# Attention's output product on split, rounded operands for three of four groups

**Profile.** How to read it: one execution, slowest core, us unless ns; L and a number is a source line. 1 busy time by engine, 2 the same in 40 slices (tenths; PEclk the granted TensorE clock), 3 DMA queues, 4 the chain that set the end, 5 groups by cost and what they waited for, 6 DMA issues and landing times.

```text
span 362.6 us, 5696 instructions
## 1 busy us (share of the span) xinstructions
PE 339.6 (94%) x2085; PEld 289.1 (80%) x2085; DVE 251.3 (69%) x405; ACT 183.6 (51%) x439; POOL 180.8 (50%) x146
## 2 busy tenths in 40 slices
PE   7998999999999999999999999999868887999996
PEld 7898999999878777777776666798767675889962
DVE  2838454657679777867884464594999999758940
ACT  4443534334376775476558563246899677030000
POOL 1564477579036761996599087860044677100000
PEclk9999999999989999999999999999986999999999
DMA  7833401200085469789958989991007000075000
GB/s 259 284 86 125 148 8 60 64 0 2 10 290 116 133 169 307 196 165 274 339 152 211 335 301 293 316 388 60 0 7 228 1 0 2 0 249 216 2 0 29
DMA packets 26253, 52.79 MB, mean 146 GB/s; under 512 B 3025, under 2 KB 18513, under 8 KB 25714
## 3 DMA queue, kind: packets, MB, share of 16 engines
q1 hardware_dynamic: 23920, 47.84, 42.6%
q10 hardware_dynamic: 2306, 4.59, 3.9%
HBM read 52.16 MB, written 0.26 MB: 145 GB/s over the span
## 4 chain that ended last, share of the span: by engine, by line
PE 73%; DVE 14%; issue 4%; ACT 3%; DMA 2%; POOL 2%; POOLq 1%; SPq 0%; DVEq 0%; ACTq 0%
PE bank L1017 16%; PE bank L1019 15%; PE bank L1018 15%; PE bank L1333 7%; DVE dBu L944 7%; PE bank L1053 4%; PE bank L1078 4%; PE bank L1314 3%; PE bank L1042 2%; DMA w_raw<-in_wv 2%; DVE dBu L951 2%; PE bank L1301 2%; DVE u_c L890 1%; POOL dBu L494 1%; PE bank L1203 1%
## 5 line engine op out<-in xcount | busy, mean ns | idle before, releaser
L867 DVE TENSOR_TENSOR PL<-bank,PH 128x512 fp32r<-128x512 f32 x68 | 46.5, 687 | 24.5 <-ACT bank L583 21.1
L582 ACT ACTIVATE PH<-bank 128x512 fp32r<-128x512 f32 x68 | 40.7, 599 | 42.6 <-PE bank L1019 42.3
L798 DVE TENSOR_REDUCE part_max<-bank 128x2 f32<-128x512 f32 (+1 forms) x72 | 44.0, 655 | 3.6 <-PE bank L1053 3.3
L494 POOL TENSOR_TENSOR dBu<-B_b,du 128x2048 f32<-128x2048 f32 x6 | 27.1, 4525 | 38.4 <-DVE dBu L951 38.4
L1301 PE MATMUL bank<-dBu,ident 128*128 128x128 f32 x256 | 35.1, 302 | 8.4 <-DVE dBu L951 8.3
L1301 PEld LDWEIGHTS bank<-dBu,ident 128*128 128x128 f32 x256 | 33.6, 215 | 9.6 <-DVE dBu L951 9.2
L583 ACT ACTIVATE bank<-bank 128x512 f32<-128x512 f32 x68 | 40.3, 593 | 0.0
L671 ACT ACTIVATE bank<-delta,a_par 128x127 f32<-128x127 f32 x112 | 33.1, 351 | 8.0 <-DVE dBu L944 8.0
L456 POOL TENSOR_SCALAR HH<-c_raw 128x1024 fp32r<-128x1024 f32 x7 | 19.6, 2796 | 33.6 <-PE bank L1019 21.6
L944 DVE TENSOR_TENSOR_SCAN dBu<-bank,dBu 128x1024 f32<-128x1024 f32 x14 | 31.3, 2272 | 0.0
L1017 PE MATMUL bank<-PH,VH 128*97 128x512 f32 (+1 forms) x70 | 30.0, 429 | 0.0
(11 more groups left out here) (178 smaller groups left out, 793.9 us busy)
## 6 DMA issues: line engine op xcount, KB each, us to landing
c_raw<-in_ctx SPq DMA_DIRECT2D x8, 512.0 KB, 4.8
w_gate<-in_gate_w SPq DMA_DIRECT2D x4, 896.0 KB, 6.3
w_up<-in_up_w SPq DMA_DIRECT2D x4, 896.0 KB, 10.1
w_raw<-in_wq SPq DMA_DIRECT2D x4, 768.0 KB, 5.2
WO<-in_wo SPq DMA_DIRECT2D x4, 768.0 KB, 10.5
w_dn<-in_down_w SPq DMA_DIRECT2D x3, 768.0 KB, 8.2
w_inu<-in_w_in ACTq DMA_DIRECT2D x1, 2048.0 KB, 14.0
w_out<-in_w_out SPq DMA_DIRECT2D x2, 768.0 KB, 7.1
```

What stands on the lines that cost most here:

```text
L494: pool.tensor_tensor(dBu[i % 3][:], B_b[:], du[:, i:i + 1, :].to_broadcast([P, N, T]), ALU.mult).then_inc(q["dBu_pool"], 1)
L582: act.activation(PH[s % NP][:], scores[s % 3][:, :], ACT.Exp, scale=SCALE)
L798: last = dve.tensor_reduce(part_max[:, 2 * m:2 * m + 2, j], bk[:, 0:2 * w].rearrange("p (g t) -> p g t", g=2), AX_X, ALU.max)
L867: dve.tensor_tensor(PL[s % NP][:], scores[s % 3][:, :], PH[s % NP][:].bitcast(F32), ALU.subtract).then_inc(q["pl_ok"], 1)
```

**Starting point.**

| what | value |
|---|---|
| median of 3 runs | 364.77 us (363.99 to 364.85) |
| profiled execution: its own time | 364.43 us |
| profiled execution: span | 362.6 us |
| TensorE matmuls busy | 339.6 us (94%) |
| VectorE, ScalarE, GpSimd busy | 251.3, 183.6, 180.8 us |
| chain that ended last, TensorE's share | 73% |
| stretch 133 to 163 us: TensorE, VectorE, ScalarE, GpSimd busy | 29.85, 23.01, 18.14, 19.48 of 30.00 us |
| granted TensorE clock, mean of the span | 0.981 |
| loads of `WO` from the sync queue, issue to landing | 4 of 768 KB, median 10.5 us |

**Task.**

```python
scores = jnp.einsum('bkgqd,bksd->bkgqs', q, k) * scale
attn = jax.nn.softmax(scores.astype(jnp.float32), axis=-1).astype(q.dtype)
out = jnp.einsum('bkgqs,bksd->bkgqd', attn, v)
out = out.reshape(b, H, q_len, HD).transpose(0, 2, 1, 3).reshape(b, q_len, H * HD)
return out @ Wo.T
...
x = x + _L0_xattn_ref(_layernorm(x, axis=-1), ctx_4096, L0_xattn_Wq, L0_xattn_Wk, L0_xattn_Wv, L0_xattn_Wo)
x = x + _L0_attn_ref(...)
x = x + _L0_ffn_ref(...)
```

**Change tried.**

`WO` becomes one float32 buffer. For groups 0 to 2 ScalarE copies it to rounded high parts `WOH`, one of four slices in each of steps 1, 2, 4 and 5 of the next group, and also copies the attention output to `o_high`. GpSimd subtracts these to get the low parts `WOL` (which lie in the place of `WO`) and `o_low` (in the place of `o_raw`), ahead of the first weight piece of each new group. The output product of groups 0 to 2 becomes three passes on the rounded parts; group 3 stays plain. The first load of `WO` stands ahead of the feed-forward weights in the sync queue, and the later three are issued by ScalarE at step 12 of each group. The names of the semaphores are left out.

```diff
--- before.py
+++ after.py
@@ -24,6 +24,7 @@
 KT = S // P
 NT = KV * KT
 LAG = 4
+HIGH = (1, 2, 4, 5)
 NP = LAG + 1
 DI = 1024
 DT = DI // P
@@ -127,12 +128,17 @@
         att.at += 3 * G * T * 4
         PH = [att.put(f"PH{i}", [P, G * T], F32R) for i in range(NP)]
         PL = [att.put(f"PL{i}", [P, G * T], F32R) for i in range(NP)]
-        WO = [att.put(f"WO{i}", [HD, G, D]) for i in range(2)]
+        WOH = att.put("WOH", [HD, G, D], F32R)
+        wo_at = att.at
+        WO = att.put("WO", [HD, G, D])
+        WOL = at(wo_at, "WOL", [HD, G, D], F32R)
         rows_at = att.at
         w_gate3 = att.put("w_gate3", [P, I])
         w_up3 = att.put("w_up3", [P, I])
         o_raw_at = att.at
         o_raw = att.put("o_raw", [HK, G * T])
+        o_low = at(o_raw_at, "o_low", [HD, G * T], F32R)
+        o_high = att.put("o_high", [HD, G * T], F32R)
 
 
         ZB = D * 4
...
@@ -386,14 +392,13 @@
                     load(dst[:, 0:n], src[g:g + 1, c * n:(c + 1) * n].to_broadcast([P, n]), f"zs_in{slots[unit]}")
                 unit += 1
 
+            load(WO[:], A["wo"][:, 0:G, :], "wo_in")
             load(w_gate3[:].bitcast(I32), A["gate_w"][:, KD - 1, :], "wgate_in")
             load_unit()
             load_unit()
             load(w_up3[:].bitcast(I32), A["up_w"][:, KD - 1, :], "wup_in")
             while unit < FIRST:
                 load_unit()
-            load(WO[0][:], A["wo"][:, 0:G, :], "wo_in0")
-            load(WO[1][:], A["wo"][:, G:2 * G, :], "wo_in1")
 
             for h in range(KV):
                 sp_q.wait_ge(q["head_done"], h + 1)
@@ -414,9 +419,6 @@
                 load(w_dn[:, lo:min(hi, IT - 1), :].bitcast(I32), A["down_w"][:, lo:min(hi, IT - 1), :], "wdn_in")
                 if hi == IT:
                     load(w_dnx[:].bitcast(I32), A["down_w"][:, IT - 1:IT, :], "wdn_in")
-                if h + 2 < KV:
-                    sp_q.wait_ge(*projected(h))
-                    load(WO[h % 2][:], A["wo"][:, (h + 2) * G:(h + 3) * G, :], f"wo_in{h % 2}")
             sp_q.wait_ge(*projected(KV - 1))
             load(w_out[2][:], A["w_out"][:, 6:DT, :], "wout_in")
             load_unit()
@@ -478,9 +480,21 @@
                 pool.wait_ge(q["deq_cast"], u + 1)
                 pool.tensor_tensor(w, w, scales_at(u)[:, 0:n], ALU.mult).then_inc(q["deq_pool"], 1)
 
+            def split_wo(h):
+
+                for half in range(2):
+                    g = slice(2 * half, 2 * half + 2)
+                    pool.wait_ge(q["wo_high"], G * h + 2 * half + 2)
+                    pool.tensor_tensor(WOL[:, g, :], WO[:, g, :], WOH[:, g, :].bitcast(F32),
+                                       ALU.subtract).then_inc(q["wo_low"], 1)
+                pool.wait_ge(q["oh_ok"], h + 1)
+                pool.tensor_tensor(o_low[:], o_raw[0:HD, :], o_high[:].bitcast(F32), ALU.subtract).then_inc(q["ol_ok"], 1)
+
             for u in range(by_pool):
                 if u == QUIET:
                     pool.wait_ge(q["xn_ok"], 4)
+                if u > 0 and owner[u] > owner[u - 1]:
+                    split_wo(owner[u])
                 dequantise(u)
             pool.wait_ge(q["head_done"], KV)
             for i in range(DT):
@@ -587,6 +601,9 @@
                     if hd >= 1:
                         act.wait_ge(*projected(hd - 1))
                     act.activation(o_raw[:], banks[2][0:HK, :], ACT.Copy).then_inc(q["o_raw_ok"], 1)
+                    if hd < KV - 1:
+                        act.wait_ge(q["o_raw_ok"], hd + 1)
+                        act.activation(o_high[:], o_raw[0:HD, :], ACT.Copy).then_inc(q["oh_ok"], 1)
                     if hd == KV - 1:
                         act.wait_ge(q["head_done"], KV)
                     if hd == KV - 2:
@@ -597,6 +614,13 @@
                                                (w_ing1[0][:], A["w_in"][:, :, DI * 6 // 4:DI * 7 // 4], "wing_late"),
                                                (w_ing1[1][:], A["w_in"][:, :, DI * 7 // 4:2 * DI], "wing_late")):
                             act.dma_start(dst, src).then_inc(q[done], 16)
+                if h >= 1 and s < NT and t in HIGH:
+                    act.wait_ge(q["wo_in"], 16 * h)
+                    g = HIGH.index(t)
+                    act.activation(WOH[:, g, :], WO[:, g, :], ACT.Copy).then_inc(q["wo_high"], 1)
+                if h >= 1 and s < NT and t == LAG + 8:
+                    act.wait_ge(*projected(h - 1))
+                    act.dma_start(WO[:], A["wo"][:, h * G:(h + 1) * G, :]).then_inc(q["wo_in"], 16)
                 if s == (KV - 1) * KT + LAG + 9:
                     act.wait_ge(*projected(KV - 2))
                     act.dma_start(w_ing0[:], A["w_in"][:, :, DI:DI * 3 // 2]).then_inc(q["wing_in"], 16)
@@ -1071,12 +1095,18 @@
                         last = pe.transpose(a[:, g:g + 1], o_raw[HD:HK, g * T:(g + 1) * T], one[HD:HK, :])
                 elif item[0] == "pr":
                     _, h, half = item
-                    if half == 0:
-                        pe.wait_ge(q[f"wo_in{h % 2}"], 16 * (h // 2 + 1))
+                    if h == KV - 1:
+                        pe.wait_ge(q["wo_in"], 16 * KV)
+                    else:
+                        pe.wait_ge(q["wo_low"], 2 * h + half + 1)
+                        pe.wait_ge(q["ol_ok"], h + 1)
                     for m, bk in enumerate((a, b)):
                         g = 2 * half + m
-                        last = pe.matmul(bk[:, :], o_raw[0:HD, g * T:(g + 1) * T], WO[h % 2][:, g, :],
-                                         start=True, stop=True)
+                        c = slice(g * T, (g + 1) * T)
+                        if h < KV - 1:
+                            last = mm3(bk[:, :], o_high[:, c], o_low[:, c], WOH[:, g, :], WOL[:, g, :], True, True)
+                            continue
+                        last = pe.matmul(bk[:, :], o_raw[0:HD, c], WO[:, g, :], start=True, stop=True)
                         if h == KV - 1 and m == 0:
                             last.then_inc(q["tail_ok"], 1)
                 last.then_inc(aux_filled[pair], 1)
```

More of the change, by code:

```diff
@@ L193, in build @@
         names = (
-            "x_in wk_in wv_in wo_in0 wo_in1 wout_in winu_in wing_in wing_late wx_in par_in ctx_in0 ctx_in1 wq_in0 wq_in1 "
+            "x_in wk_in wv_in wo_in wo_high wo_low oh_ok ol_ok wout_in winu_in wing_in wing_late wx_in par_in ctx_in0 ctx_in1 wq_in0 wq_in1 "
             "zs_in0 zs_in1 zs_in2 zs_in3 zs_in4 zs_in5 zs_in6 zs_in7 zs_in8 zs_in9 zs_in10 zs_in11 zs_in12 zs_in13 wgate_in wup_in wdn_in out_done "
```

**Predicted.** The prediction took TensorE to bound the kernel in the attention steps; waits of 3.9 us less 2.0 saved gave +1.9 us, so 366.8 us, 8 times in 10 between 363.7 and 369.5.

**Outcome.** Change in run time: +0.93%.

| | before | after |
|---|---|---|
| median of 4 runs each | 364.54 us (363.99 to 364.85) | 368.06 us (366.98 to 368.42) |
| ratio, 95% interval | | 1.0093 (1.0068 to 1.0118) |
| profiled execution: its own time, span | 364.43, 362.6 us | 367.95, 366.1 us |

The change costs 3.5 us. From the page after: busy time by engine, and the chain that ended last.

What follows compares the result with a forecast made beforehand.

Steps and rivals of the forecast that it cites:

- The saving of 0.33 us in each of six calls, 2.0 in all: Output product, groups 0 to 2: six rounded products take 1.40 us against 1.72, saving 2.0 us over six calls.
- A wait of 1.7 us at group 0: Group 0's first call waits some 1.7 us: 6.1 us of subtractions, 5.5 us of room, last piece about 1 us later.
- Next to no wait at group 1: Group 1's call: next to no wait for low parts, because the first wait has already moved the call.
- A wait of 2.2 us at group 2: Group 2's first call: about 2.2 us of waiting, as ScalarE's late extra copies delay GpSimd's second subtraction.
- A few tenths for the last load of the output matrix: Last load of the output matrix: issued late, it may add a few tenths of a us.
- costs whatever TensorE waits for: Attention steps: TensorE is the bound, so its waits count as cost, 3.9 us in all, against 2.0 saved.

**Why the prediction was right on the side, and where its sum fell short.**

Before the change, all groups' output products were plain float32 from a buffer filled in time; after it those of groups 0 to 2 were three rounded passes that needed low parts from GpSimd. A group's product is made in two calls of two heads each, and both wait for the low parts. I predicted 366.8 us, slower by some 2, with a range of 363.7 to 369.5. Measured were 368.06, slower by 3.5 (ratio 1.0093, interval 1.0068 to 1.0118). **The main cause is that TensorE, which bounds these steps, waits for GpSimd's low parts: in the profiled execution 1.84 us at group 0's first call and 1.47 at group 2's, and it loses another 1.47 us to half clock behind the first wait.** With the same low parts made but not waited for, the kernel took 362.81 us, faster than the 364.32 measured beside it.

- *The saving of 0.33 us in each of six calls, 2.0 in all.* Right. With the waits gone a call took 1.39 us against 1.72, and the attention steps that hold these groups' calls were 1.81 shorter than before the change. Of the missing 0.2 some goes to ScalarE's extra copies: in group 3's first steps the changed kernel's copy of the attention output starts 1.00 us behind the start of the product it waits for, where it was 0.74 before, and TensorE then waits 0.25 us for it.
- *A wait of 1.7 us at group 0, because six microseconds of subtractions start behind the last weight piece, which the earlier load moves by 1 us.* Right in its sizes: the piece ended 1.1 us later, the subtractions took 5.97 us, and the call started 1.84 us late. That the earlier load moved the piece fits the trace, where GpSimd's first piece in attention starts at 108.05 us instead of 105.62, but no run put the load back alone.
- *Next to no wait at group 1, because the first wait moves its call.* Right, with nothing to spare: the low part ended at 177.72 and the call started at 177.87, 0.03 us behind its turn. With no waits in the kernel this call started at 174.09, ahead of the end of its low part at 175.15. What set the end in the changed kernel was ScalarE's last copy of the matrix, for which GpSimd stood 2.68 us.
- *A wait of 2.2 us at group 2, because ScalarE's copies come late.* The mechanism was right, the size too large: 1.47. GpSimd's second subtraction stood 1.34 us for the copy. With ScalarE's copies moved to steps 0 to 3 of the group TensorE's wait was gone, and the stretch 1.52 us shorter.
- *A few tenths for the last load of the output matrix, issued late.* Not in the change's trace: from the last copy of the output to the next normalised rows both kernels take 8.68 us. In the trace of a variant, with early copies and the wait filled, it did cost 0.7.
- *The step that failed: that the change "costs whatever TensorE waits for".* It counted a wait at its length. Behind the first wait the granted clock was 0.50 for about 3 us, and work that takes 1.88 us took 3.35. With eight products of no use in the same wait the clock stayed at 1.00 and the kernel took 366.23 us, close to my 366.8, which had no term for the clock. That closeness is partly luck: the wait at group 2, 0.7 us too large in my sum, stands against growth that the sum did not have. And in the kernel with ScalarE's copies earlier the same eight products left the median where it was (365.59 us against 365.65), so 1.47 is what one trace shows, and not a mean.

Between ScalarE's first and last copy of the attention output, a time that holds all calls of groups 0 to 2, the kernel grew by 3.34 us. The two waits, the half clock and the saving make 1.84 + 1.47 + 1.47 - 1.81 = 2.97 of them. Another 0.22 is that a group's first call takes 1.45 to 1.47 us where it waits, instead of 1.39; the last 0.15 are not assigned.

The Trainium skill's page "TensorE: Matmul & The Clock Gate" says under "What's actually happening" that the array's clock is either at its full 2.4 GHz or at half of it, and that recent activity decides. The granted clock of 0.50 and 1.00 in this case's rows agrees; rows between these are stretches of 2 us in which it changed.

**What to carry to other kernels.**

Where one engine bounds a stage and takes its work in order, a faster product pays only if its new operands are ready before its turn: compare the end of the preparing engine's queue with the start of the call, group by group, not the busy shares. GpSimd was busy half of the time and still late: in group 0 its subtractions stood behind weight pieces that waited for their own transfers, and in group 2 one of them stood for ScalarE's copy. And a wait on TensorE may cost more than its length; if it can't be removed, products that do nothing useful in it can keep the clock, though of the two kernels in which this was tried only one became faster in the median.

**What the hardware showed that I had not expected.**

A single idle gap of 1.84 us, on a TensorE that was busy before and after it, was followed by half clock. The clock didn't fall at once: the first six products behind the gap still followed each other at about 0.23 us, and those at 0.43 us began 1.5 us after the restart and lasted 3.35 us. Gaps of 1.47 us, in group 2 of the same trace, and of 1.74 us, in the trace with ScalarE's copies earlier, were not followed by it. And the gap's length alone does not decide: in the trace of the kernel before, TensorE stood 0.73 and 0.32 us where attention begins (98 to 100.5 us), and its products followed at 0.43 us from 102.8 to 104.9, at a granted clock of 0.50 between 102 and 104; in the changed kernel the same two gaps, 0.73 and 0.33 us, were followed by a clock of 1.00. With one trace of each, whether every execution of the changed kernel pays it was not measured; its four times lie within 1.4 us.

GpSimd's subtraction of two operands took 2.39 us for 1024 columns and 1.26 for 512, also while VectorE was busy 2.00 of 2.00 us beside it (140 to 142 us). The Trainium skill's page "GPSIMD Engine Reference", section "Elementwise — side-by-side cycle accounting", puts a two-operand operation on GpSimd at about twice VectorE's time; here VectorE's subtraction of 512 columns, on 128 partitions and with one operand in the accumulators, took 0.69 us, and GpSimd's, on 96 partitions, 1.26, which is 1.8 times as long, so the trace agrees roughly.
